# Two bias rows as three bf16 rows in one matmul, and dt, B and C columns of a mixer's projection in one 96-column product

### What does this kernel compute?

```python
# mixer
x_dbl = xs @ W_xdbl                                    # 128 -> 64 + 16 + 16 columns
dt_low, Bc, Cc = jnp.split(x_dbl, [DT_RANK, DT_RANK + D_STATE], axis=-1)
dt = dt_low @ W_dt + inv_dt
delta = jax.nn.softplus(dt + inv_dt)
y = _selective_scan(xs, delta, A, Bc, Cc, D)
y = jnp.concatenate([y, z], axis=-1)
return y @ W_out + b_out                               # b_out: one row of 128
# attention
q = jax.nn.relu(jnp.einsum('bsd,ed->bse', x_seq, Wq) + bq)
k = jax.nn.relu(jnp.einsum('bsd,ed->bse', x_seq, Wk) + bk)
v = jnp.einsum('bsd,ed->bse', x_seq, Wv) + bv          # bv: one row of 128
```

### Which lines change?

The two bias rows are each loaded three times, at partitions 0, 32 and 64 of an f32 tile that is zero elsewhere. Once, at the start, VectorE splits them in three bf16 parts (the rounded value, the rounded rest, the rest of that) and puts one part at each of these partitions of `bias_3`. A bias is then added by a bf16 product of 96 rows of ones with 96 rows of `bias_3`. Four such products are made for each item, where four f32 products of one row stood. In the projection, one product with all 96 columns of W_xdbl gives dt_low, B and C by column in one bank; one copy of 96 rows moves them to `x_dbl`, where a product for dt_low, one for C and a copy for each stood. B by token is made as before.

```diff
-        ones = sb("ones", [P])
+        ones = sb("ones", [P], BF16)
+        bias_hi = sb("bias_hi", [2, P], BF16)
+        bias_mid = sb("bias_mid", [2, P], BF16)
+        bias_3 = sb("bias_3", [2, P], BF16)
-        w_dt_low = sb("w_dt_low", [RANK])
-        w_bc = sb("w_bc", [2 * STATES])
+        w_dbl = sb("w_dbl", [RANK + 2 * STATES])
...
+        bias_f = state[:, 2, 0:T].rearrange("p (a n) -> p a n", a=2)
+        bias_rest = state[:, 3, 0:T].rearrange("p (a n) -> p a n", a=2)
...
-                (bv[0:1], d["bv"].rearrange("(a n) -> a n", a=1)),
...
-                sp.wait_ge(c_rows_ready.sem, c_rows_ready.at(b))
-                sp.dma_start(c_dram[b], c_rows[0:STATES]).then_inc(c_saved.sem, 16)
+                sp.wait_ge(x_dbl_ready.sem, x_dbl_ready.at(b))
+                sp.dma_start(c_dram[b], x_dbl[RANK + STATES:RANK + 2 * STATES]).then_inc(c_saved.sem, 16)
...
+            pool.memset(bias_f[:], 0.0).then_inc(consts_pool.sem, 1)
+            pool.memset(bias_3[:], 0.0).then_inc(consts_pool.sem, 1)
...
                     copy(b_tok[:], c_ps[:, T:T + H * STATES].rearrange("p (h n) -> p h n", h=H)).then_inc(b_tok_ready.sem, 1)
-                    copy(dt_low[0:RANK], b_ps[0:RANK, T:2 * T]).then_inc(dt_low_ready.sem, 1)

                     act.wait_ge(c_saved.sem, c_saved.at(b, 0))
-                    copy(c_rows[0:STATES], b_ps[0:STATES, 0:T]).then_inc(c_rows_ready.sem, 1)
+                    copy(x_dbl[0:RANK + 2 * STATES], b_ps[0:RANK + 2 * STATES, T:2 * T]).then_inc(x_dbl_ready.sem, 1)
...
+            act.wait_ge(consts_pool.sem, consts_pool.at(0))
+            load(act, "bias", [(bias_f[32 * k:32 * k + 1, n], d[name].rearrange("(a n) -> a n", a=1))
+                               for k in range(3) for n, name in enumerate(("b_out", "bv"))])
             load(act, "mixer", [
-                (w_dt_low[:], d["W_xdbl"][:, 0:RANK]),
-                (w_bc[:], d["W_xdbl"][:, RANK:RANK + 2 * STATES]),
+                (w_dbl[:], d["W_xdbl"]),
...
-                (b_out[0:1], d["b_out"].rearrange("(a n) -> a n", a=1)),
             ])
...
                     for h in range(H):
-                        mm(c_ps[:, T + h * STATES:T + (h + 1) * STATES], xs[:, h * P:(h + 1) * P], w_bc[:, 0:STATES])
-                    mm(b_ps[0:STATES, 0:T], w_bc[:, STATES:2 * STATES], xs[:])
-                    mm(b_ps[0:RANK, T:2 * T], w_dt_low[:], xs[:]).then_inc(proj_done.sem, 1)
+                        mm(c_ps[:, T + h * STATES:T + (h + 1) * STATES], xs[:, h * P:(h + 1) * P],
+                           w_dbl[:, RANK:RANK + STATES])
+                    mm(b_ps[0:RANK + 2 * STATES, T:2 * T], w_dbl[:], xs[:]).then_inc(proj_done.sem, 1)
                 if slot == DT:
                     pe.wait_ge(b_tok_ready.sem, b_tok_ready.at(b))
-                    pe.wait_ge(dt_low_ready.sem, dt_low_ready.at(b))
-                    mm(c_ps[:, 0:T], w_dt[0:RANK], dt_low[0:RANK]).then_inc(dt_done.sem, 1)
+                    pe.wait_ge(x_dbl_ready.sem, x_dbl_ready.at(b))
+                    mm(c_ps[:, 0:T], w_dt[0:RANK], x_dbl[0:RANK]).then_inc(dt_done.sem, 1)
...
                         mm(at, z[:, h * P:(h + 1) * P], w_out[:, 1], start=False, stop=False)
-                        last = mm(at, ones[0:1], b_out[0:1], start=False)
+                        last = mm(at, ones[0:96], bias_3[0:96, 0], start=False)
...
                         mm(at, x2_t[:, h * P:(h + 1) * P], wv[:], stop=False)
-                        last = mm(at, ones[0:1], bv[0:1], start=False)
+                        last = mm(at, ones[0:96], bias_3[0:96, 1], start=False)
...
+            vec.wait_ge(*loads["bias"])
+            vec.tensor_copy(bias_hi[0:96], bias_f[0:96]).then_inc(consts_vec.sem, 1)
+            vec.wait_ge(consts_vec.sem, consts_vec.at(0, 10))
+            vec.tensor_tensor(bias_rest[0:96], bias_f[0:96], bias_hi[0:96], ALU.subtract).then_inc(consts_vec.sem, 1)
+            vec.wait_ge(consts_vec.sem, consts_vec.at(0, 11))
+            vec.tensor_copy(bias_mid[0:96], bias_rest[0:96]).then_inc(consts_vec.sem, 1)
+            vec.tensor_copy(bias_3[0:1], bias_hi[0:1]).then_inc(consts_vec.sem, 1)
...
```

More of the change, by code:

```diff
@@ L210, in build @@
         w_skip = sb("w_skip", [P])
-        b_out = sb("b_out", [P])
         moe_gu = sb("moe_gu", [EXPERTS, 2, P])
@@ L223, in build @@
         bk = sb("bk", [1])
-        bv = sb("bv", [P])
         gamma = sb("gamma", [1])
@@ L246, in build @@
         z = sb("z", [T])
-        dt_low = sb("dt_low", [T])
-        c_rows = sb("c_rows", [T])
+        x_dbl = sb("x_dbl", [T])
         c_all = sb("c_all", [STATES, T])
@@ L367, in build @@
         loads = {}
-        consts_pool = signal("consts_pool", 6)
-        consts_vec = signal("consts_vec", 9)
+        consts_pool = signal("consts_pool", 8)
+        consts_vec = signal("consts_vec", 16)
         made = signal("made", 7)
@@ L379, in build @@
         proj_done = signal("proj_done")
-        dt_low_ready = signal("dt_low_ready")
-        c_rows_ready = signal("c_rows_ready")
+        x_dbl_ready = signal("x_dbl_ready")
         c_saved = signal("c_saved", 16)
@@ L815, in mixer @@
                     for h in range(H):
-                        mm(c_ps[:, T + h * STATES:T + (h + 1) * STATES], xs[:, h * P:(h + 1) * P], w_bc[:, 0:STATES])
-                    mm(b_ps[0:STATES, 0:T], w_bc[:, STATES:2 * STATES], xs[:])
-                    mm(b_ps[0:RANK, T:2 * T], w_dt_low[:], xs[:]).then_inc(proj_done.sem, 1)
+                        mm(c_ps[:, T + h * STATES:T + (h + 1) * STATES], xs[:, h * P:(h + 1) * P],
+                           w_dbl[:, RANK:RANK + STATES])
+                    mm(b_ps[0:RANK + 2 * STATES, T:2 * T], w_dbl[:], xs[:]).then_inc(proj_done.sem, 1)
                 if slot == DT:
                     pe.wait_ge(b_tok_ready.sem, b_tok_ready.at(b))
-                    pe.wait_ge(dt_low_ready.sem, dt_low_ready.at(b))
-                    mm(c_ps[:, 0:T], w_dt[0:RANK], dt_low[0:RANK]).then_inc(dt_done.sem, 1)
+                    pe.wait_ge(x_dbl_ready.sem, x_dbl_ready.at(b))
+                    mm(c_ps[:, 0:T], w_dt[0:RANK], x_dbl[0:RANK]).then_inc(dt_done.sem, 1)
                 if slot == DECAYS:
                     pe.wait_ge(du_ready.sem, du_ready.at(b))
-                    pe.wait_ge(c_rows_ready.sem, c_rows_ready.at(b))
                     to_columns(b_ps, du[:].rearrange("p (h n) -> p h n", h=H)).then_inc(du_turned.sem, 1)
@@ L1372, in _ @@
             vec.tensor_scalar(inv_dt2[:], inv_dt[:], 2.0, None, ALU.mult).then_inc(consts_vec.sem, 1)
+            vec.wait_ge(*loads["bias"])
[5 more added lines that the diff above has]
+            vec.tensor_copy(bias_3[0:1], bias_hi[0:1]).then_inc(consts_vec.sem, 1)
+            vec.wait_ge(consts_vec.sem, consts_vec.at(0, 13))
+            vec.tensor_tensor(bias_rest[0:96], bias_rest[0:96], bias_mid[0:96], ALU.subtract).then_inc(consts_vec.sem, 1)
+            vec.tensor_copy(bias_3[32:33], bias_mid[32:33]).then_inc(consts_vec.sem, 1)
+            vec.wait_ge(consts_vec.sem, consts_vec.at(0, 15))
+            vec.tensor_copy(bias_3[64:65], bias_rest[64:65]).then_inc(consts_vec.sem, 1)
             vec.wait_ge(consts_vec.sem, consts_vec.at(0))
```

### Where does the old version spend its time?

How to read it: one execution, slowest core, us unless ns; L and a number is a source line. 1 busy time by engine, 2 the same in 40 slices (tenths; PEclk the granted TensorE clock), 3 DMA queues, 4 the chain that set the end, 5 groups by cost and what they waited for, 6 DMA issues and landing times.

```text
span 2309.2 us, 43626 instructions
## 1 busy us (share of the span) xinstructions
PE 2030.5 (88%) x14960; PEld 1662.9 (72%) x14960; DVE 1807.9 (78%) x5968; ACT 1406.9 (61%) x3654; POOL 789.4 (34%) x1034
## 2 busy tenths in 40 slices
PE   3669999999999999999999999999999999999886
PEld 2457777777777777777777777777777777777664
DVE  3328888888888888888888888888888888888876
ACT  4546666666666666665666666666666666666432
POOL 3323344332334442234444223444322344432200
PEclk7679999999999999999999999999999999999998
DMA  6111101111110111111011111101111100111000
GB/s 181 39 40 40 42 6 40 43 42 40 42 42 6 40 43 42 40 43 42 6 41 42 42 40 42 42 6 40 42 42 41 42 33 15 40 43 40 1 3 5
DMA packets 33505, 86.91 MB, mean 38 GB/s; under 512 B 4290, under 2 KB 27908, under 8 KB 28932
## 3 DMA queue, kind: packets, MB, share of 16 engines
q1 hardware_dynamic: 32354, 83.91, 9.9%
q10 hardware_dynamic: 930, 0.21, 0.0%
HBM read 79.39 MB, written 4.72 MB: 36 GB/s over the span
## 4 chain that ended last, share of the span: by engine, by line
PE 50%; POOL 15%; ACT 13%; issue 12%; DVE 7%; POOLq 0%; DVEq 0%; ACTq 0%
PE pick_sum L785 13%; POOL y_pair L566 10%; PE mid L785 10%; PE pick L785 8%; PE c_ps L785 7%; PE b_ps L785 6%; PE mid_acc L785 3%; PE b_ps L790 2%; POOL state_c L560 2%; ACT L663 2%; ACT L749 2%; ACT L752 2%; DVE dots L1329 1%; ACT x L621 1%; DVE e_w L1129 1%
## 5 line engine op out<-in xcount | busy, mean ns | idle before, releaser
L560 POOL TENSOR_TENSOR state_c<-state,c_all 128x512 f32<-128x512 f32 x224 | 285.9, 1276 | 144.6 <-DVE state L1049 144.6
L633 ACT ACTIVATE dBu_t<-du_t,b_tok 128x128 f32<-128x128 f32 x1024 | 318.3, 392 | 4.0 <-DVE hi_names L1389 3.8
L588 POOL TENSOR_TENSOR minus_mean_middle<-zero,mean_var_middle 128x2 f32<-128x2 f32 x64 | 12.6, 196 | 893.9 <-DVE mean_var_middle L1031 893.9
L566 POOL TENSOR_TENSOR y_pair<-y_pair,state_c 128x512 f32<-128x512 f32 x224 | 284.9, 1272 | 17.6
L785 PE MATMUL mid<-moe_gu,x_t 128*128 128x256 f32 x1024 | 256.1, 389 | 4.9 <-ACT e_h L615 4.0
L785 PE MATMUL pick_sum<-w_up,dots 128*128 128x128 f32 x2048 | 252.0, 276 | 3.5 <-DVE dots L1329 3.5
L1329 DVE TENSOR_TENSOR dots<-pick,dots 128x512 f32<-128x512 f32 x256 | 169.5, 682 | 108.4 <-PE pick L785 107.9
L785 PE MATMUL pick<-x_t,w_down 128*128 128x256 f32 x1024 | 245.6, 388 | 0.0
L785 PEld LDWEIGHTS pick_sum<-w_up,dots 128*128 128x128 f32 x2048 | 238.7, 192 | 3.9 <-DVE dots L1329 3.9
L785 PEld LDWEIGHTS mid<-moe_gu,x_t 128*128 128x128 f32 x1024 | 189.9, 193 | 48.5 <-ACT e_h L615 21.8
L785 PEld LDWEIGHTS pick<-x_t,w_down 128*128 128x128 f32 x1024 | 178.9, 189 | 61.0 <-ACT sim L615 21.1
(11 more groups left out here) (208 smaller groups left out, 4458.5 us busy)
## 6 DMA issues: line engine op xcount, KB each, us to landing
c_all<-c_dram SPq DMA_DIRECT2D x32, 2048.0 KB, 7.2
x_in<-in_x SPq DMA_DIRECT2D x32, 128.0 KB, 2.1
out<-x SPq DMA_DIRECT2D x32, 128.0 KB, 1.8
w_down<-in_down_t SPq DMA_DIRECT2D x1, 1024.0 KB, 7.5
hot_lo<-in_expert_lo SPq DMA_DIRECT2D x1, 1024.0 KB, 7.5
moe_gu<-in_moe_Wg SPq DMA_DIRECT2D x1, 512.0 KB, 4.2
moe_gu<-in_moe_Wu SPq DMA_DIRECT2D x1, 512.0 KB, 5.8
moe_d<-in_moe_Wd SPq DMA_DIRECT2D x1, 512.0 KB, 6.5
```

The costliest lines, as they stand in the source:

```text
L560: pool.tensor_tensor(product, state[:, c % RING], c_all[:, 2 * c:2 * c + 2].rearrange("p n t -> p (n t)"), ALU.mult)\
L566: pool.tensor_tensor(y_pair[:], y_pair[:], product, ALU.add).then_inc(pair_added.sem, 1)
L633: last = act.activation(dBu_t[:, c % 2, n, h], du_t[:, h], ACT.Copy, scale=b_tok[:, h, 2 * c + n:2 * c + n + 1])
```

### How long did it take before?

| | us |
|---|---|
| median of 3 runs | 2311.68 (2311.08 to 2317.76) |
| the profiled execution | 2311.12 |
| its span | 2309.2 |
| TensorE matmuls busy | 2030.5 (88%) |
| TensorE weight loads busy | 1662.9 (72%) |
| VectorE busy | 1807.9 (78%) |
| ScalarE busy | 1406.9 (61%) |
| GpSimd busy | 789.4 (34%) |

### Faster or slower?

Run time went down by 4.1%.

| | before | after |
|---|---|---|
| median us | 2314.17 (4 runs, 2311.08 to 2317.76) | 2219.57 (4 runs, 2218.37 to 2221.20) |
| ratio | | 0.959 (95% interval 0.957 to 0.961) |
| profiled execution, span | 2311.12, 2309.2 | 2221.20, 2219.1 |
| TensorE matmuls busy | 2030.5 | 1931.5 |
| ScalarE, VectorE busy | 1406.9, 1807.9 | 1399.1, 1803.9 |

The kernel is faster by 94.6 us, where 58 were forecast (2311.68 to 2254). The kernel before was timed again beside the experiments, with 2320.32 and 2316.50 us, and each ratio there is to the one taken beside it.

A forecast was written before the change was run, and what follows sets the result against it. The prediction took a chain of waits through projection, QKV products and mixer's output as the bound: 1.98 us a round, 63 us in 32 rounds, off 2311.68 us, against some 5 us of later start, gives 2254 us, range 2234 to 2286.

The forecast's parts named there:

- the sum: Chain through projection, QKV products and mixer's output: 0.54 us plus 1.44 us, 1.98 us a round, 63 us in 32 rounds.
- A bias step: Four bias products at QKV and the mixer's output: each from 0.51 to about 0.15 us, 1.44 us a round, all on the chain.
- The projection: Projection on TensorE: one of two 256-column f32 products goes, saving 0.54 us a round; the dropped C copy saves nothing.
- The later start: Kernel start: six bias loads of about 0.5 us each and eight small VectorE operations cost some 5 us once.
- The rival: Bias step keeps 0.51 us, a second half-clock stretch adds 1.3 us a round: about 2342 us; chance of slower 0.04.

### Why was the prediction wrong?

**The direction was right, and the size of a round by luck.** The prediction said that cheaper bias products and one f32 product less take 1.98 us off the chain of each of 32 rounds. A round that keeps its full clock where it counts (undisturbed, below) went from 66.26 us to 64.30 us, 1.96 us less, by the starts of GpSimd's `y_sum`, which comes once a round. That is 61 us over 31 rounds, two thirds of the 90 us between the two profiled executions, and the main cause of the gain: f32 products of one row made cheap and one f32 product of 256 columns gone, on the chain. That the two figures agree is luck, since errors in the terms cancelled (below).

**The step that failed is the clock: the sum took the number of half-clock rounds as given.** The prediction had seen that TensorE falls to half clock behind its idle time of 1.77 us before the mixer's input, and that the convolution behind it then costs more; it used this only for the way in which the time would end slower. In the trace of the kernel before, 23 of the 28 steady rounds (those behind the first three) had such a stretch and took about 67.95 us; in the changed kernel's 10 of 28 had one, at 65.95 us. 13 rounds fewer at 1.67 us each are 22 us, and this is why the time, 2219.6 us, lies below the range of 2234 to 2286: with them it would be about 2242. The prediction also priced a stretch too low, at 1.3 us from the convolution alone; the products just ahead of the convolution are slowed too. The clock's part was tested by filling that idle time with six products whose results nobody reads: the kernel before fell from 2320 to 2274 us on one chip, the changed one took 2207 us there (2220 us unfilled, in other measurements; as ratios to the kernel before, 0.951 and 0.959), and the difference between the two fell from 94 us to 67 us. Undisturbed rounds kept their lengths. The runs of the parts show the same. With the projection's part alone 12 of 28 rounds were disturbed and the kernel took 2275.6 us, some 25 us less than 0.63 us a round off the 2320.3 us of that chip would give; with the bias part alone none was, and it took 2224.9 us, within 6 us of the full change although each of its undisturbed rounds is 0.59 us longer.

The idle time itself did not change: TensorE waited for the mixer's input 54.9 us in all before, 54.9 after, 54.8 with the bias part alone. So the same gap was followed by half clock in 23, 10 or 0 of 28 rounds, in kernels with rounds of different length. The Trainium skill, TensorE: Matmul & The Clock Gate, section "What's actually happening", says that the chip's watch on TensorE's activity is free-running and does not start with the kernel. These counts agree with that: busy times were alike, 1.89 of 4 us around the gap in a disturbed and an undisturbed round, and what differed, as far as the rows show, is when the gap came. No run moved the gap in time and left all else alone, so why a given round loses its clock stays open; and each count is of one execution.

**Two terms of the sum were mis-sized, and cancelled.** A bias step was priced at 0.51 us before and 0.15 us after, a gain of 0.36 us. It fell to 0.06 us, and behind one of the two the next step takes 0.28 instead of 0.32 us: a gain of 0.47 us a step (the mixer's output with its two bias products took 3.00 us and takes 2.06). Four are 1.88 us and not 1.44. The projection gave 0.61 us and not 0.54, since its 256-column product also starts 0.46 us behind the first 16-column one and no longer 0.55 us. Against this, the prediction let all of it count on the chain, and this step failed too. At QKV VectorE's queue, with two one-hot products ahead of the attention's weights, became the last to arrive, and TensorE waited 35.4 us for it in all instead of 20.8. From the end of the softplus to the product with these weights the chain took 5.34 us instead of 5.68. With bv's two products put back as one f32 row, the wait was 20.8 us again, this stretch took 5.68 us again, and an undisturbed round took 64.63 us: the two steps give 0.33 us a round and not 0.94 us.

**What made the one-row product dear is its one row.** With the f32 products and the old projection kept, but the bias products widened to 96 rows of which 95 are zero, a step cost 0.22 us like its f32 neighbours, an undisturbed round took 65.11 us (66.26 before) and the kernel 2239.1 us, where the kernel before took 2316.5 us on that chip. At the mixer's output 0.67 of the 0.94 us are gained by the rows (3.00 to 2.33 us), 0.27 us by the type at 96 rows (2.33 to 2.06). The load of the one row of weights started 0.42 us after the load before it; with 96 rows the loads start 0.22 us apart, each under the matmul ahead of it. The Trainium skill, TensorE: Matmul & The Clock Gate, section "Step-by-step: what each phase is for", says that TensorE pulls a weight load ahead of matmuls in flight when their row groups don't conflict or it goes to the background buffer, and that the load's time doesn't depend on the number of rows. The second holds here (0.30 us for the f32 load of 96 rows, 0.29 for the one of one row); for the first, the trace shows only the outcome, that no load was drawn ahead on either side of the one-row product.

**The later start was too high.** The prediction took 5 us off for six more loads and eight small operations. TensorE's first matmul starts 1.08 us later (11.50 instead of 10.42 us), and by the first `y_sum` the changed kernel is 1.4 us ahead. The first three rounds gain 9.5 us where three times 1.96 would be 5.9. In the first two of them TensorE has some 70 us at half clock before and some 58 after, which is a likely cause; no run took that apart. So the 32 us between the 90 measured and the 58 forecast are 22 us of clock, 6 us of start (5 taken off and 1.4 gained), and some 4 us in the first rounds.

**The rival (slower by a dear bias step and one more half-clock stretch a round) did not occur**: the step lost 0.47 us, and the stretches became fewer.

### What carries over to other kernels?

Count the rounds in which the clock falls before pricing a change that shortens a loop: here each was worth 1.67 us, nearly as much as the work removed from a round (1.96), and every kernel with another length of round had another number of them; compare undisturbed rounds to judge the work, and fill the gap with throw-away products to see what is left without it, with a look at whether the clock then falls elsewhere, as it did in 3 of 28 rounds of the filled kernel before. A product with one row among products with 128 rows can be the dearest of its group (0.51 against 0.22 us here); widened with zero rows it cost no more than the others. Where a chain has several engines close together, look at who arrives next to last (here VectorE, which was ready for the attention's weights only 0.25 us ahead of TensorE) before counting a gain in full.

### What did the runs show of the hardware?

- Six added f32 products a round, 1.5 us of TensorE's time, made the kernel before 46 us faster (2320.32 to 2274.01), while undisturbed rounds kept their 66.26 us and the granted clock of an execution rose from at most 0.949 to at least 0.962.
- The same idle time before the mixer's input (54.8 or 54.9 us in all) was followed by half clock in 23, 12, 10, 4, 2 and 0 of 28 rounds, with undisturbed rounds of 66.26, 65.63, 64.30, 65.11, 64.63 and 64.89 us.
- A half-clock stretch need not cost anything. In the round from 1088.17 to 1152.47 the changed kernel has one at 1108 to 1112, where VectorE is the last to arrive, and still takes 64.30 us. Without the cheaper bias products at QKV, rounds with a stretch in that place take up to 64.96 us instead of 64.63. The windows of the first:

```profile
1108.00:1110.00 2.00, 2.00 (x39) 1.94 (x40) 1.39 (x3) 1.97 (x3) 0.00 (x0) 0.60 0.63 205
1110.00:1112.00 2.00, 2.00 (x34) 1.97 (x32) 1.18 (x4) 1.17 (x4) 0.00 (x0) 0.55 1.06 442
```

- An f32 product of 1 row and 128 columns costs 0.51 us between products of 128 rows, one of 96 rows 0.22 us, and a bf16 one of 96 rows 0.06 us.
